# Local attention in a Perceiver block: value products tiled by query block, and paddings ahead of the selection matrices

**Profile.** How to read it: one execution, slowest core, us unless ns; L and a number is a source line. 1 busy time by engine, 2 the same in 40 slices (tenths; PEclk the granted TensorE clock), 3 DMA queues, 4 the chain that set the end, 5 groups by cost and what they waited for, 6 DMA issues and landing times.

```text
span 322.2 us, 7204 instructions
## 1 busy us (share of the span) xinstructions
PE 263.3 (82%) x2271; PEld 144.3 (45%) x2271; DVE 228.1 (71%) x403; ACT 132.3 (41%) x205; POOL 126.3 (39%) x199
## 2 busy tenths in 40 slices
PE   3999676866877899999999999996496566569994
PEld 2644222533434335555446353643375455343553
DVE  5787989696879967575655656565267677759984
ACT  1577577102020165655645455543143422124541
POOL 3757787439300154433444544442620000011551
PEclk9999799597597999999999999998778957558999
DMA  6401000240000010000000000000000000000000
GB/s 186 142 3 33 21 14 0 72 200 1 3 2 1 2 35 11 4 2 0 0 0 0 0 2 0 0 2 0 3 1 2 2 2 2 0 0 3 0 2 33
DMA packets 5706, 6.33 MB, mean 20 GB/s; under 512 B 1584, under 2 KB 4784, under 8 KB 5552
## 3 DMA queue, kind: packets, MB, share of 16 engines
q1 hardware_dynamic: 5536, 5.98, 5.9%
q10 hardware_dynamic: 144, 0.00, 0.0%
HBM read 5.65 MB, written 0.26 MB: 18 GB/s over the span
## 4 chain that ended last, share of the span: by engine, by line
PE 44%; DVE 26%; issue 10%; POOL 10%; ACT 4%; DMA 2%; DVEq 1%; POOLq 1%; SPq 0%; ACTq 0%
PE ps L602 4%; DVE qq L1261 4%; PE ps L656 3%; POOL reg L404 3%; PE ps L605 3%; DVE reg L1354 3%; PE ps L698 3%; DVE reg L1383 3%; PE ps L520 3%; PE ps L673 3%; PE ps L522 3%; PE ps L521 3%; PE ps L700 2%; PE ps L699 2%; DVE reg L1389 2%
## 5 line engine op out<-in xcount | busy, mean ns | idle before, releaser
L404 POOL CAST reg<-reg 128x512 f16<-128x512 f32 x64 | 50.7, 792 | 85.9 <-PE ps L700 55.9
L1383 DVE TENSOR_TENSOR reg<-reg 128x512 f16<-128x512 f32 x64 | 43.9, 695 | 34.5 <-POOL reg L404 34.5
L970 ACT ACTIVATE qq<-ps 128x1024 f16<-128x1024 f32 (+6 forms) x43 | 28.7, 685 | 35.6 <-PE ps L748 10.4
L1022 ACT ACTIVATE reg<-ps,reg 128x512 f32<-128x512 f32 x48 | 31.5, 686 | 23.0 <-DVE reg L1383 17.4
L970 ACT ACTIVATE reg<-ps 128x1024 f16<-128x1024 f32 (+2 forms) x24 | 18.1, 754 | 47.2 <-PE ps L571 36.2
L1354 DVE TENSOR_REDUCE reg<-ps 128x1024 f32 x24 | 28.7, 1222 | 4.5 <-PE ps L605 3.4
L602 PE MATMUL ps<-zcT,qq 128*128 x96 | 22.8, 328 | 8.6 <-DVE reg L1354 4.2
L1389 DVE SCALAR_TENSOR_TENSOR reg<-ps,reg 128x1024 f16<-128x1024 f32 x16 | 19.5, 1221 | 8.3 <-ACT reg L1027 8.3
L444 POOL TENSOR_TENSOR rsl<-rsl,neghalf 128x3 f32<-128x3 f32 (+1 forms) x4 | 2.8, 704 | 55.8 <-DVE rsl L1200 55.8
L1027 ACT ACTIVATE reg<-ps 128x1024 f16<-128x1024 f32 x16 | 16.4, 1023 | 17.6 <-PE ps L656 15.0
L605 PE MATMUL ps<-mkb,identb 128*128 128x512 bf16 x48 | 22.1, 460 | 0.0
(11 more groups left out here) (241 smaller groups left out, 571.2 us busy)
## 6 DMA issues: line engine op xcount, KB each, us to landing
reg<-in_L_ffn_w SPq DMA_DIRECT2D x1, 2112.0 KB, 7.9
raw<-in_ctx SPq DMA_DIRECT2D x6, 128.0 KB, 2.2
reg<-in_L_xattn_Wkv SPq DMA_DIRECT2D x2, 256.0 KB, 4.7
reg<-in_L_xattn_Wq SPq DMA_DIRECT2D x1, 512.0 KB, 6.2
reg<-in_L_xattn_Wkv SPq DMA_DIRECT2D x1, 512.0 KB, 7.1
wo_s<-in_L_xattn_Wout SPq DMA_DIRECT2D x1, 512.0 KB, 8.3
xs<-in_x SPq DMA_DIRECT2D x1, 256.0 KB, 5.2
qq<-reg SPq DMA_DIRECT2D x16, 4.0 KB, 1.8
```

Source lines behind the costliest of these rows:

```text
L404: pool.tensor_copy(ph[:, k, :], p32[:, k, :]).then_inc(s["p_hi"], 1)
L970: return act.activation(o, i, ACT.Copy)
L1022: act.activation(p32[:, k, :], ps[:, k, :], ACT.Exp, bias=bias, scale=XSCALE).then_inc(s["exp_done"], 1)
L1383: dve.tensor_tensor(pl[:, k, :], p32[:, k, :], ph[:, k, :], ALU.subtract).then_inc(s["p_ready"], 1)
```

**Starting point.**

- time, median of 3 runs: 324.51 us (322.34 to 324.68)
- the profiled execution's own time: 324.1 us
- its span: 322.2 us
- TensorE busy: 263.3 us (82%)
- VectorE busy: 228.1 us (71%)
- ScalarE busy: 132.3 us (41%)
- GpSimd busy: 126.3 us (39%)

**Computes.**

```python
def local_attention(x, Wq, bq, Wk, bk, Wv, bv, Wo, bo):    # x: (4, 128, 128)
    H, dk, WINDOW = 16, 8, 32
    def proj(W, b):
        return (x @ W + b).reshape(B, S, H, dk).transpose(0, 2, 1, 3)
    q, k, v = proj(Wq, bq), proj(Wk, bk), proj(Wv, bv)
    scores = einsum('bhqd,bhkd->bhqk', q, k) / sqrt(dk)
    local = abs(idx[:, None] - idx[None, :]) <= WINDOW // 2
    attn = softmax(where(local, scores, -1e9), axis=-1)
    out = einsum('bhqk,bhkd->bhqd', attn, v)
    return out.transpose(0, 2, 1, 3).reshape(B, S, D) @ Wo + bo

x = x + cross_attention(context, layernorm(x), ...)
x = x + local_attention(layernorm(x), ...)
x = x + experts(layernorm(x), ...)
```

**Change tried.** The paddings are filled before the selection matrices, and TensorE waits for the matrices only ahead of their first use. The output projection of the cross attention's last batch goes directly behind the query and key projections, and VectorE's residual and moments behind it move ahead of its work on the local values. The product with the values is cut by query block: 32 queries as weights against the 9 columns of their own window, 192 small matmuls a batch in place of 48. The result then lies with every block's columns at the same place, and one reciprocal and one multiplication over 128 partitions take the place of four and four over 32. The count that TensorE waits for on the constants goes up by one.

```diff
@@ GpSimd
                     if k == 0 and batches[0] == 0:
+                        pads()
                         stack_picks()
-                        pads()
...
-        N_CONST = 6 + 9 + 1 - 1 + 2 + 5
+        N_CONST = 6 + 9 + 1 + 2 + 5
@@ TensorE, local_values
                 for k in range(8):
                     for a, w in ((0, 0), (0, 1), (1, 0)):
-                        for r in range(2):
-                            own = slice(64 * r, 64 * r + 64)
-                            mm = pe.matmul(ps[:, 2 + r, 36 * k:36 * k + 36], paT[a][own, b % 2, 128 * k:128 * k + 128],
-                                           vw[own, w, b, :, k, :], start=a + w == 0, stop=a == 1, skip_group_check=True)
+                        for j in range(4):
+                            for r in range(2):
+                                own = slice(64 * r, 64 * r + 64)
+                                c = 128 * k + 32 * j
+                                mm = pe.matmul(ps[32 * j:32 * j + 32, 2 + r, 9 * k:9 * k + 9],
+                                               paT[a][own, b % 2, c:c + 32], vw[own, w, b, j, k, :],
+                                               start=a + w == 0, stop=a == 1, skip_group_check=True)
@@ TensorE, order
             pe.wait_ge(s["late_in"], LATE)
-            pe.wait_ge(s["const_done"], N_CONST)
             pe.wait_ge(s["pads_done"], 6)
             query_key(0)
+            project(B - 1)
             pe.matmul(ps[:, 3, 0:128], ab[:, 3:4].broadcast_to([128, 128]), aw[:, 3, :], start=True, stop=True
                       ).then_inc(s["bo_fill"], 1)
             value_windows(0)
-            project(B - 1)
+            pe.wait_ge(s["const_done"], N_CONST)
             stack_first()
@@ VectorE, local_norm
-                o = ps[:, 2:4, 0:288].rearrange("p a (k j d) -> p a k j d", k=8, j=4)
+                o = ps[:, 2:4, 0:72].rearrange("p a (k d) -> p a k d", d=DK + 1)
                 if b >= 1:
                     dve.wait_ge(s["a_oT"], b)
-                for j in range(4):
-                    own = slice(32 * j, 32 * j + 32)
-                    ins = dve.reciprocal(ra[own], o[own, :, :, j, DK])
-                link(ins)
-                for j in range(4):
-                    own = slice(32 * j, 32 * j + 32)
-                    ins = dve.tensor_tensor(oa[own].rearrange("p (a k d) -> p a k d", a=2, k=8), o[own, :, :, j, 0:DK],
-                                            ra[own][:, :, :, None].broadcast_to([32, 2, 8, DK]), ALU.mult)
+                link(dve.reciprocal(ra, o[:, :, :, DK]))
+                ins = dve.tensor_tensor(oa.rearrange("p (a k d) -> p a k d", a=2, k=8), o[:, :, :, 0:DK],
+                                        ra[:, :, :, None].broadcast_to([128, 2, 8, DK]), ALU.mult)
                 ins.then_inc(s["a_o"], 1)
@@ VectorE, order
             split_query_key(0)
+            residual(B - 1)
+            dve.wait_ge(s["x1_done"], B + 1)
+            moments(xs, GROUPS[1])
             dve.wait_ge(s["bo_fill"], 1)
             dve.tensor_tensor(abr, ps[:, 3, 0:128], abr, ALU.add).then_inc(s["bo_done"], 1)
             dve.wait_ge(s["pads_done"], 6)
             values_low(0)
-            residual(B - 1)
-
-
-            dve.wait_ge(s["x1_done"], B + 1)
-            moments(xs, GROUPS[1])
             stacked_keys(0)
```

**Outcome.** The kernel now needs 2.8% more time.

The kernel after takes 333.43 us (median of 4 runs, 332.44 to 334.01), the kernel before 324.6 us in the same comparison: a ratio of 1.0281, with a 95% interval of 1.0239 to 1.0324. It is slower, by 9 us.

A forecast was written before the change was run, and what follows sets the result against it. Bound by a chain of short steps hopping between TensorE, VectorE, ScalarE and GpSimd; 1.7 us gained at the start, 1.3 us lost in the second part, together 0.4 us gained on 324.5: 324.1 us, 8 in 10 between 320.9 and 327.2.

The forecast's parts named there:

- small products cost their issue: Products with the values: 192 small ones issue at 11.6 ns each, about 2.2 us a batch, not 0.91: 1.3 us more.
- the whole tiling at 1.3 us lost: Local attention: shorter normalisation against longer products, summed over the four batches, 1.3 us lost.
- The rival: Products with the values: 576 extra ones run out of instructions at 20 ns each, 329 us; slower by over 1%: 0.13.
- four reciprocals and four multiplications become two operations: Normalisation on VectorE: 1.06 + 1.19 us a batch become 0.25 + 0.35, 1.6 us less.
- its gain taken by the transposes in batches 0 and 1, whole in batch 3: Normalisation: about 0.3 us lost over batches 0 and 1 behind later transposes; batch 3 gains 1.6 and loses 1.3.
- paddings ahead of the matrices bring the query projection forward: Start of the local attention: paddings over at about 227.7, projection about 1.9 us earlier, net 1.7 us gained.
- The 0.2 us counted as lost for the moved output projection: Cross attention's last batch: output projection no longer between value windows and stacking, less slack for VectorE and ScalarE, 0.2 us lost.

The follow-up runs named there:

- run 192: Not a follow-up run: "run" is a verb here, for a loop over the 192 small products a batch of the kernel after; not tried, so no measured time.

**Why the prediction was wrong.**

The forecast was 324.1 us, a change within 1%. Measured were 333.43 us against 324.6. The main cause is the supply of instructions to TensorE. Its program comes in packets of 16 KB, here called blocks: 21 of them in place of 16. 144 more products in each of four batches are 1152 more instructions, and they come in so dense a run that TensorE stands still for 10.2 us in all until the next block is there. With the products and the normalisation of before put back, and the rest of the change kept, the kernel took 323.56 us and had no such stop.

- **That small products cost their issue, 11.6 ns each, so 2.2 us a batch in place of 0.91.** This is the step that failed. The rate came from a run of 64 scores that showed no stop. Without a stop the products were even quicker than assumed: 192 in 1.73 us, 9 ns each. Where 128 of them filled a block of 16 KB, the block took 1.19 us of products and 3.46 us from its start to the start of the next, 27 ns each. The forecast put the whole tiling at 1.3 us lost; it lost 9.9 us (the kernel after against the one with the old products), or 10.3 us where the tiling was changed alone (333.89 against 323.61). A rate from a short run is no rate for a long one.
- **The rival, that they run out of instructions at 20 ns each, for 329 us.** The mechanism was the right one; the forecast gave all outcomes slower by over 1% together 0.13. It was priced as two exposed batches, but all of them showed stops: batch 0 behind its products, in the transposes (1.6 us), the others within the products (3.4, 2.7 and 2.6 us).
- **That the fetch matters and not the small tile** was shown both ways. With the same tile but a third of the products (two of the three parts left out) the kernel took 319.8 us with 0.6 us of stops; with two thirds it took 328.6 us with 7.4 us of stops. With the old tiling and the old normalisation, and three one-column products more for each old one, it took 337.6 us, with the same 21 blocks and stops of 5.5 us, the rest being the extra products' own time.
- **What the Trainium skill says of it.** Its page "Runtime: NRT & Kernel Launch", section "Instruction fetch mechanics", states that an engine's instructions are refilled in 16 KiB blocks of 256 and that the cost of crossing a border is mostly hidden. The size agrees with this trace: 128 pairs between two stops, 16 KB a packet. That it is mostly hidden holds for the kernel before, with no stop in the attention. It does not hold for the kernel after, with five stops of 1.1 to 2.7 us; here the measurement decides.
- **That four reciprocals and four multiplications become two operations of 0.25 + 0.35 us.** Right: 0.26 + 0.29 us in place of 1.06 + 1.19. The 9.9 us that the tiling costs are 10.2 us of stops and about 3.3 us of products (four batches of 1.73 in place of 0.91), less some 3.6 us. These 3.6 are what is left over, not measured by themselves; the kernel with a third of the small products, 3.8 us below the one with the old products, gives about 3.2 us by the same sum. Four times 1.7 us would be 6.8, so about half of what the shorter normalisation saves came off the time, near the 3.9 us that the forecast's own terms add up to. In which batches it did, as the forecast had it (its gain taken by the transposes in batches 0 and 1, whole in batch 3), no run shows.
- **That paddings ahead of the matrices bring the query projection forward by 1.9 us, for 1.7 us net.** The wait for the paddings did go. But the projection then waited for the normalised rows of VectorE, which took 2.85 us in place of 1.13, since GpSimd now zeroed the selection matrices beside them (two of the three operations lasted until the zeroing was over). Before, the zeroing ended as the rows began. The new order alone gained 0.7 us (323.56 against 324.23; the interval of the ratio includes 1). With one wait more, so that the zeroing starts behind the rows, they took 0.85 us and the kernel 321.72 us, 2.5 us below the kernel before. So the term was right for the wait that it removed and missed the engine that the moved work collides with. Part of those 2.5 us may be TensorE's clock: in the profiled executions the projection ran in 1.53 us there, in 2.23 without the wait and in 2.90 before. The 0.2 us counted as lost for the moved output projection was not measured by itself.
- **What stays open.** No run here tells what sets off the packet of a block, and what fills the 2.2 to 2.8 us from the packet to the first instruction of its block. In a block of products alone the packet of the next came some 1.1 us behind its start. In two blocks in which TensorE also waited for other engines it came some 4 and 5.7 us behind, and they too ended in stops, of 1.1 and 2.7 us. The form that would run 192 small products from few instructions, a loop over them, wasn't tried on the chip.

**What to carry to other kernels.**

Before one matmul is cut into four, count the instructions of the whole run as well as their length: here a block of 128 pairs of weight load and matmul, in one dense run, needed 3.5 us from its start to the start of the next, with small tiles and with large ones, and a run of products could meet a stop of up to 2.7 us wherever a block ended in it. A rate measured on 64 small matmuls behind a wait doesn't hold for 192. And when work moves on GpSimd, look at what VectorE does in its new place: beside three small operations on the chain, 2 us of zeroing left 0.7 us of a gain that came to 2.5 us once the zeroing started behind them.

**What was unexpected of the hardware.**

- A block of TensorE's program is 16 KB, 256 instructions by the count between stops. In a dense run the packet came some 1.1 us after the block before it was entered (269.6 to 269.8 behind 268.56), with that block as good as used up, and at all five stops TensorE went on 2.2 to 2.8 us behind the packet. It shows as "issue" in the middle of a group of matmuls. A slow block does not guard against it: the block entered at 272.02 lasted until 277.79, waits included, but its packet came only at 277.6 to 277.8, and 2.65 us of stop followed. The borders that by the count of 256 lie inside the first run of 192 and inside the run of 153 at 285.87 passed without one.
- Three VectorE operations on 128x128 float32, 0.85 us together with no zeroing beside them, took 2.85 and 3.53 us beside a GpSimd zeroing of 128x2048 float16, which itself went from 1.80 to 2.12 us. Two of the three lasted until the zeroing was over (231.05 behind 230.97 in the kernel after). The Trainium skill's "GPSIMD Engine Reference", section "Specifications", states that GpSimd's interfaces to the buffer (SBUF) are shared with VectorE, with contention for two kinds of VectorE instruction, those in a 2-port performance mode and those with two inputs in the buffer. Both stretched rows show such contention; which kind the three operations are, no row here shows. The copies of GpSimd that follow the zeroing lay beside the same operations in the kernel before, and those took 1.13 us (1.00 and 1.26 in the two other kernels with the old order).
- Small products into tiles of 64 rows by 32 columns followed each other at 9 ns at the lower level of the granted clock (0.50, 1.2 GHz); of 64 rows by 128 columns, three in four of one column, at about 14 ns at the same level.
